# Returning the mixture's rows by one accumulating indirect transfer per tile

## The edit

The slot rows in DRAM become records of 514 values: the row, its routing weight and its token's number. The eviction takes the record's weight as its scale, and one indirect transfer with addition per tile puts the rows onto the output, which holds `t.x` from the start of the mixture. Slots that no token uses point to 128 rows behind the output. `slots_out`, the gathers, the additions on VectorE and the final stores are gone. The second choice's records lie in a tile of their own (`second`), copied by ScalarE. The ring of row tiles has 8 buffers; 4 are loaded ahead as before.

```diff
-        zeros = sb("a_zeros", [P, D])
+        zeros = sb("a_zeros", [P, RECORD])
...
+            sp.dma_start(t.normed[:, :, D + 1], io.tokens[:, 0:NB], allow_slow_non_contiguous=True).then_inc(s.tokens_in, 16)
             sp.wait_ge(zeroed, 1)
+            sp.dma_start(io.out[NB * P:NB * P + P, :], zeros[:, 0:D]).then_inc(s.out_sem, 16)
+            sp.dma_start(zeros[:, D + 1:D + 2], io.tokens[:, NB:NB + 1], allow_slow_non_contiguous=True).then_inc(misc_in, 16)
+            sp.wait_ge(misc_in, 16 * 6)
             sp.dma_start(io.slots_in.rearrange("(n p) d -> p n d", p=P),
-                         zeros[:, :].unsqueeze(1).broadcast_to([P, TILES, D])).then_inc(s.slots_zeroed, 16)
+                         zeros[:, :].unsqueeze(1).broadcast_to([P, TILES, RECORD])).then_inc(s.slots_zeroed, 16)
...
-            v.wait_ge(misc_in, 16 * 5)
+            v.wait_ge(misc_in, 16 * 6)
...
+ROWS_RING = 8
+RECORD = D + 2
...
+            sp.dma_start(second[:, :, D + 1], io.tokens[:, 0:NB], allow_slow_non_contiguous=True).then_inc(s.tokens_in, 16)
+            for b in range(NB):
+                sp.dma_start(io.out[P * b:P * (b + 1), :], t.x[:, b, :]).then_inc(s.out_sem, 16)
...
             def rows_load(k):
-                if k >= ROWS_AHEAD:
-                    sp.wait_ge(x_tr, k - ROWS_AHEAD + 1)
+                if k >= ROWS_RING:
+                    sp.wait_ge(y_added, 16 * (k - ROWS_RING + 1))
...
-            def y_store(k):
-                sp.wait_ge(y_out, k + 1)
-                sp.dma_start(io.slots_out[P * k:P * (k + 1), :], y[k % 2][:, :]).then_inc(y_sent[k % 2], 16)
...
-                if k >= 2:
-                    y_store(k - 2)
-            y_store(TILES - 2)
-            y_store(TILES - 1)
-            for b in range(NB):
-                sp.wait_ge(added, b + 1)
-                sp.dma_start(io.out[b:b + 1, :, :].rearrange("b t c -> (b t) c"), t.x[:, b, :]).then_inc(out_sem, 16)
-            sp.wait_ge(out_sem, 16 * NB)
+            sp.wait_ge(y_added, 16 * TILES)
...
-            for b in range(NB):
-                for k in range(2):
+            pool.wait_ge(s.tokens_in, 16 * 2)
+            for k, records in enumerate((t.normed, second)):
+                for b in range(NB):
+                    if k:
+                        pool.wait_ge(copied, b + 1)
                     nc.gpsimd.indirect_dma_start(
                         out=io.slots_in, out_offset=bass.IndirectOffsetOnAxis(ap=rows[:, k, b:b + 1], axis=0),
-                        in_=t.normed[:, b, :], in_offset=None, bounds_check=TILES * P - 1).then_inc(sent, 16)
...
-                    nc.gpsimd.indirect_dma_start(
-                        out=back[:, k, b, :], out_offset=None, in_=io.slots_out,
-                        in_offset=bass.IndirectOffsetOnAxis(ap=rows[:, k, b:b + 1], axis=0),
-                        bounds_check=TILES * P - 1).then_inc(got[b], 16)
+                        in_=records[:, b, :], in_offset=None, bounds_check=TILES * P - 1).then_inc(sent, 16)
+
+            pool.wait_ge(s.out_sem, 16 * (NB + 1))
+            for k in range(TILES):
+                pool.wait_ge(y_out, k + 1)
+                if k:
+                    pool.wait_ge(y_added, 16 * k)
+                token = rows_in[k % ROWS_RING][:, D + 1:D + 2].bitcast(mybir.dt.uint32)
+                nc.gpsimd.indirect_dma_start(
+                    out=io.out, out_offset=bass.IndirectOffsetOnAxis(ap=token, axis=0), in_=y[k % 2][:, :],
+                    in_offset=None, bounds_check=NB * P + P - 1, compute_op=ALU.add).then_inc(y_added, 16)
...
+            for k, records in enumerate((t.normed, second)):
+                then_wait(nc.vector.tensor_scalar(records[:, :, D], weight[:, k, :], UNSCALE, None, ALU.mult))
...
-            for b in range(NB):
-                v.wait_ge(got[b], 32)
-                for k in range(2):
-                    ins = nc.vector.scalar_tensor_tensor(out=t.x[:, b, :], in0=back[:, k, b, :],
-                                                         scalar=weight[:, k, b:b + 1], in1=t.x[:, b, :], op0=ALU.mult,
-                                                         op1=ALU.add)
...
             def y_evict(k):
                 act.wait_ge(down, k + 1)
                 if k >= 2:
-                    act.wait_ge(y_sent[k % 2], 16 * (k // 2))
-                nc.scalar.activation(y[k % 2][:, :], ps_y[k % 2][:, :], ACT.Copy, scale=UNSCALE).then_inc(y_out, 1)
+                    act.wait_ge(y_added, 16 * (k - 1))
+                nc.scalar.activation(y[k % 2][:, :], ps_y[k % 2][:, :], ACT.Copy,
+                                     scale=rows_in[k % ROWS_RING][:, D:D + 1]).then_inc(y_out, 1)
+
+            def second_copy(b):
+                act.wait_ge(normed, 2 * b + 1)
+                nc.scalar.activation(second[:, b, 0:D], t.normed[:, b, 0:D], ACT.Copy).then_inc(copied, 1)
...
             last.then_inc(g_out, 1)
+            for b in range(NB):
+                second_copy(b)
             w1_high(1, (1,))
```

More of the change, by code:

```diff
@@ L972, in _ @@
             self_deviations(nc, pool, t, s, 1)
-            pool.wait_ge(misc_in, 16 * 5)
+            pool.wait_ge(misc_in, 16 * 6)
             def mixture_deviations(d, k):
@@ L1062, in mixture_input @@
             def mixture_input(d):
-                mixture_normalise(t.normed[:, d, :], t.x[:, d, :], d, 0)
+                mixture_normalise(t.normed[:, d, 0:D], t.x[:, d, :], d, 0)
                 v.wait_ge(m_normed, 2 * d + 1)
-                mixture_variance(t.normed[:, d, :], d, 1)
+                mixture_variance(t.normed[:, d, 0:D], d, 1)
             def scale(b):
@@ L1114, in _ @@
                         v.wait_ge(g_tr, d)
-                    mixture_normalise(m_hat[:, :], t.normed[:, d, :], d, 1)
+                    mixture_normalise(m_hat[:, :], t.normed[:, d, 0:D], d, 1)
                 if b is not None and a is None:
@@ L1314, in mixture @@
                         for half in (t.cT_hi, t.cT_lo)]
-        rows_in = [sb(f"rows_in{u}", [P, D]) for u in range(ROWS_AHEAD)]
+        rows_in = [sb(f"rows_in{u}", [P, RECORD]) for u in range(ROWS_RING)]
         xT_hi, xT_lo = [[sb(f"m_xT_{half}{u}", [P, NC, P], F16) for u in range(2)] for half in ("hi", "lo")]
@@ L1319, in mixture @@
         y = [sb(f"m_y{u}", [P, D]) for u in range(2)]
-        back = sb("m_back", [P, 2, NB, D])
+        second = sb("m_second", [P, NB, RECORD])
         stats, mv, rstd = sb("m_stats", [P, 2, 6]), sb("m_mv", [P, 2, 2]), sb("m_rstd", [P, 2])
@@ L1350, in mixture @@
         w1_in, w2_in = s.w1_in, s.w2_in
-        rows_got = [sem(f"rows_got{u}") for u in range(ROWS_AHEAD)]
+        rows_got = [sem(f"rows_got{u}") for u in range(ROWS_RING)]
         w1_hi_s, w1_lo_s, w2_hi_s, w2_lo_s = s.w1_hi, s.w1_lo, sem("w2_hi_s"), sem("w2_lo_s")
@@ L1355, in mixture @@
                                                  sem("m_y_out"))
-        y_sent, got, added = [sem(f"y_sent{u}") for u in range(2)], [sem(f"got{b}") for b in range(NB)], sem("m_added")
-        out_sem = sem("out_sem")
+        y_added, copied = sem("y_added"), sem("m_copied")
         def w1_split(w, i):
@@ L1400, in rows_load @@
             def rows_load(k):
-                if k >= ROWS_AHEAD:
-                    sp.wait_ge(x_tr, k - ROWS_AHEAD + 1)
-                sp.dma_start(rows_in[k % ROWS_AHEAD][:, :], io.slots_in[P * k:P * (k + 1), :]
-                             ).then_inc(rows_got[k % ROWS_AHEAD], 16)
-            def y_store(k):
-                sp.wait_ge(y_out, k + 1)
-                sp.dma_start(io.slots_out[P * k:P * (k + 1), :], y[k % 2][:, :]).then_inc(y_sent[k % 2], 16)
+                if k >= ROWS_RING:
+                    sp.wait_ge(y_added, 16 * (k - ROWS_RING + 1))
+                sp.dma_start(rows_in[k % ROWS_RING][:, :], io.slots_in[P * k:P * (k + 1), :]
+                             ).then_inc(rows_got[k % ROWS_RING], 16)
             w1_load(2)
@@ L1446, in _ @@
             pool.wait_ge(rowed, 1)
-            for b in range(NB):
-                for k in range(2):
+            pool.wait_ge(s.tokens_in, 16 * 2)
[3 more added lines that the diff above has]
+                        pool.wait_ge(copied, b + 1)
                     nc.gpsimd.indirect_dma_start(
                         out=io.slots_in, out_offset=bass.IndirectOffsetOnAxis(ap=rows[:, k, b:b + 1], axis=0),
-                        in_=t.normed[:, b, :], in_offset=None, bounds_check=TILES * P - 1).then_inc(sent, 16)
-            for u in range(2):
-                pool.wait_ge(y_sent[u], 16 * ((TILES + 1 - u) // 2))
-            for b in range(NB):
-                for k in range(2):
-                    nc.gpsimd.indirect_dma_start(
-                        out=back[:, k, b, :], out_offset=None, in_=io.slots_out,
-                        in_offset=bass.IndirectOffsetOnAxis(ap=rows[:, k, b:b + 1], axis=0),
-                        bounds_check=TILES * P - 1).then_inc(got[b], 16)
```

(29 more changed lines are left out.)

## The computation

```python
xf = layernorm(x)
probs = softmax(layernorm(xf, ln_gamma, ln_beta) @ gate_w.T)          # 512 tokens, 8 experts
rw, sel = top_k(probs, 2)
comb = sum(one_hot(sel, 8) * rw[..., None], axis=1)
h = gelu(einsum('nc,efc->enf', xf, w1))            # 512 -> 1024
y = einsum('enf,ecf->enc', h, w2)                  # 1024 -> 512
x = x + einsum('enc,ne->nc', y, comb)
```

## The kernel as it stood

| | |
|---|---|
| median of 3 runs | 1072.74 us (1068.12 to 1072.76) |
| profiled execution, its own time | 1070.07 us |
| its span | 1068.3 us |
| busy: TensorE, VectorE, ScalarE, GpSimd | 85%, 65%, 49%, 35% |
| DMA over the span | 136.35 MB, 128 GB/s |
| mean granted TensorE clock | 0.928 |

### Profiler output for the unedited kernel

How to read it: one execution, slowest core, us unless ns; L and a number is a source line. 1 busy time by engine, 2 the same in 40 slices (tenths; PEclk the granted TensorE clock), 3 DMA queues, 4 the chain that set the end, 5 groups by cost and what they waited for, 6 DMA issues and landing times. The chain is left out here.

```text
span 1068.3 us, 24399 instructions
## 1 busy us (share of the span) xinstructions
PE 910.2 (85%) x10361; PEld 621.3 (58%) x10361; DVE 692.6 (65%) x1007; ACT 522.3 (49%) x790; POOL 376.1 (35%) x290
## 2 busy tenths in 40 slices
PE   4788999999999999999999999577856149999891
PEld 4555666766765776676676577333434147667660
DVE  4765587656677645777544455865764738899872
ACT  2432454455344554345544445423454339888870
POOL 1120466445565445665345455413310310000003
PEclk9779999999999999999999999678977569999996
DMA  9333221342121341022332112029000378999934
GB/s 325 94 83 107 63 53 34 104 130 80 44 61 44 99 139 41 23 61 61 119 101 62 26 37 61 2 72 419 13 1 5 115 309 314 371 398 411 373 114 137
DMA packets 47783, 136.35 MB, mean 128 GB/s; under 512 B 8942, under 2 KB 10734, under 8 KB 43834
## 3 DMA queue, kind: packets, MB, share of 16 engines
q1 hardware_dynamic: 46396, 130.61, 36.3%
q0 software_dynamic: 1280, 4.20, 1.2%
HBM read 97.01 MB, written 11.04 MB: 101 GB/s over the span
## 5 line engine op out<-in xcount | busy, mean ns | idle before, releaser
L400 POOL TENSOR_TENSOR acc_pool<-acc_pool,pT 128x1024 f32<-128x1024 f32 x92 | 216.6, 2355 | 170.0 <-ACT pT L649 168.3
L507 DVE TENSOR_REDUCE mpart<-ps_b 128x1 f32<-128x512 f32 x256 | 175.2, 686 | 99.9 <-PE ps_b L786 98.8
L649 ACT ACTIVATE pT<-ps_s 128x1024 f32<-128x1024 f32 x128 | 130.8, 1022 | 215.5 <-PE ps_s L808 215.2
L770 PE MATMUL ps_a<-wv_hi,cT_hi 128*128 128x128 f16 x1024 | 185.9, 221 | 0.0
L772 PE MATMUL ps_a<-wv_hi,cT_lo 128*128 128x128 f16 x1024 | 184.7, 220 | 0.0
L771 PE MATMUL ps_a<-wv_lo,cT_hi 128*128 128x128 f16 x1024 | 184.6, 219 | 0.0
L502 DVE TENSOR_TENSOR k_lo<-k_f,k_hi 128x512 f16<-128x512 f32 x64 | 71.6, 1118 | 68.1 <-ACT k_hi L633 67.8
L786 PE MATMUL ps_b<-k_stack,q_stack 98*128 98x512 f16 x256 | 98.6, 385 | 11.9 <-DMA k_stack<-k_lo 6.1
L770 PEld LDWEIGHTS ps_a<-wv_hi,cT_hi 128*128 128x128 f16 x1024 | 100.3, 98 | 12.0 <-issue 11.9
L808 PE MATMUL ps_s<-q_stack,k_stack 98*128 98x128 f16 x1024 | 99.3, 225 | 7.3 <-ACT pT L649 6.9
L771 PEld LDWEIGHTS ps_a<-wv_lo,cT_hi 128*128 128x128 f16 x1024 | 100.7, 98 | 5.9
(11 more groups left out here) (232 smaller groups left out, 1804.8 us busy)
## 6 DMA issues: line engine op xcount, KB each, us to landing
w_raw<-in_w SPq DMA_DIRECT2D x30, 2048.0 KB, 10.6
raw<-in_context SPq DMA_DIRECT2D x16, 1024.0 KB, 5.8
k_stack<-k_hi SPq DMA_DIRECT2D x256, 64.0 KB, 2.0
k_stack<-k_lo SPq DMA_DIRECT2D x128, 64.0 KB, 2.0
slots_in<-a_zeros SPq DMA_DIRECT2D x1, 3840.0 KB, 14.1
rows_in<-slots_in SPq DMA_DIRECT2D x15, 256.0 KB, 9.6
slots_out<-m_y SPq DMA_DIRECT2D x15, 256.0 KB, 9.6
q_stack<-k_stack SPq DMA_DIRECT2D x12, 128.0 KB, 2.3
```

The lines of the kernel that those rows point to most:

```text
L400: nc.gpsimd.tensor_tensor(acc_pool[:, :], pT[:, 0, :] if p == 1 else acc_pool[:, :], pT[:, p % PT, :], ALU.add).then_inc(pool_add, 1)
L507: nc.vector.tensor_reduce(mpart[:, j, kb:kb + 1], bank_b(step)[:, :], AX.X, ALU.max).then_inc(p1_max, 1)
L649: nc.scalar.activation(pT[:, p % PT, :], ps_s[:, :], ACT.Exp, scale=SM_SCALE).then_inc(exp_done, 1)
L770: nc.tensor.matmul(to, cT_hi[:, c, keys], t.wv_hi[:, c, col], start=(c == 0), stop=False)
```

## Expected

The prediction took TensorE and the DMA engines to be full inside the loop, so only the tail and front counted: 1072.7 - 15 + 1.7 + 0.3 = 1059.7 us, between 1053 and 1069 us.

## On the chip

New time over old: 0.9835, so faster.

| | before | changed |
|---|---|---|
| median of 4 runs | 1070.74 us (1068.12 to 1072.76) | 1052.64 us (1051.88 to 1054.7) |
| ratio of changed to before | | 0.9835, 95% interval 0.9804 to 0.9867 |
| span of the profiled execution | 1068.3 us | 1050.7 us |
| DMA over the span | 136.35 MB | 134.56 MB |

A forecast was written before the change was run, and what follows sets the result against it.

The forecast's parts named there:

- Inside the loop I count nothing: Loop over the tiles: no saving, as TensorE (47.97 of 50 us busy) and the DMA engines (406 GB/s) were taken as full.
- The tail: Behind the last eviction: one indirect transfer of 6 us replaces the slot return that ended 21 us behind; gives back 15 us.
- The front: Start of the last stage: four added ScalarE copies cost about 1.7 us; token loads in self attention may cost 0.3 us.
- the exponential of the routing: Routing on ScalarE: follows gT by 4.4 us or more instead of 2.7, behind four copies; costs about 1.7 us.
- the token loads: Small loads at the start of self attention: may cost 0.3 us.
- The strongest way to the other side: Loop: chained additions of 15 us against 12.1 us a tile lose 2.9 us on 13 tiles, near 1097 us; slower 0.11.

## Looking back

### Why the prediction was right about the side and short of the size

The prediction was 1059.7 us from 1072.7, that is 13.0 us less, with a range from 1053 to 1069 us. Measured were 1052.64 us, just under the range, and 18.1 us less than the 1070.74 us that the kernel before has with its fourth run. As a saving, 18.1 us lies within the 4 to 20 that the range allowed. The main cause was named rightly: the return of the slots behind the loop, eight gathers, eight additions and four stores, gave way to one transfer, and the last eviction stands 7.86 us from the end where it stood 21.65. The second cause, 8.0 us in the loop, was missed.

**The step that failed: "Inside the loop I count nothing".** It reasoned that TensorE, busy 47.97 of 50 us, and the DMA engines, at a share of 1.01, were both full, so eviction waits had nowhere to go. A chain of waits said otherwise. Before, an eviction waited for the store of two tiles back; that store was issued 13.9 us after its own eviction, because the in-order sync queue held it behind a weight load that waits for VectorE; it then took 9.6 us. One turn of the chain, from the eviction at 950.87 us to that at 974.36, is 13.9 + 9.6 = 23.5 us for two tiles, 11.7 us for one; with the stores that landed later, nine tiles took 12.2 us each, against 10.98 us of TensorE work. The changed kernel issues each transfer from GpSimd when the eviction is done, without that weight load ahead. With the kernel before given nothing but four buffers for the evicted rows, first to last eviction took 147.52 us instead of 156.67; with nothing but the store issued ahead of the weight loads, 147.51. With the whole change it took 148.63.

The wait reached TensorE, and the trace before shows it there. Its waits from 900 to 1046 us (us in total, times, longest us):

```profile
ACT m_y L1614 <- DMA slots_out<-m_y: 14.6, 9, 4.3
...
PE ps_h L1701 <- DVE m_xT_lo L1557: 7.7, 8, 2.2
```

ScalarE, held at an eviction, was late with what VectorE and then TensorE needed, and TensorE's eight waits come to 7.7 us, most of the 9.2. With four buffers it has no such wait there. So 47.97 of 50 us was not full: the 2 us left, and the 3 us left in the 50 before, were what could be won. What the eviction waits had beyond that was TensorE working ahead. Four tiles before (evictions at 950.87 and 999.36 us), and four with four buffers:

```profile
core 0: us, PE busy (x) PEld busy (x) DVE busy (x) ACT busy (x) POOL busy (x), PEclk, DMA share, GB/s
950.87:999.36 48.49, 46.45 (x533) 34.07 (x531) 44.97 (x29) 42.07 (x40) 0.00 (x0) 1.00 1.01 405
```

```profile
944.90:988.83 43.93, 43.93 (x500) 32.56 (x498) 43.09 (x29) 42.49 (x40) 0.00 (x0) 1.00 1.01 426
```

Of the 4.6 us by which the first stretch is longer, 2.0 are idle time and 2.5 are 33 matmuls more: while the eviction at 999.36 waited 2.8 us for its store, TensorE was already at the tile behind it. And a DMA share of 1.01 at 406 GB/s did not mean that no more could be moved: with four buffers the same share moved 426 GB/s.

**The tail was priced at 15 us and gave 13.8.** The forecast took 6 us from the end of the last eviction: 0.8 to wake GpSimd, 4.1 for the transfer by the gather's landing, and 1 for reading the destination, for which it had no row. It was 7.2 us. With the addition left out it was 4.7, so the addition costs 2.45 us there and not 1: 0.3 since the last transfer must wait for the one before it, and 2.1 in the transfer, 6.05 us from issue to the end against 3.92.

**The front was priced at 2.0 us and took 2.3, from partly other causes.** The four copies on ScalarE delay the exponential of the routing, the step for which 1.7 us was forecast. ScalarE's timeline of the changed kernel:

```profile
833.89 1.51 ACT L1621 ACTIVATE gT<-ps_x,affine 128x128 f32<-128x128 f32 x4 [0.75 <-PE ps_x L1656]
835.28 2.19 ACT L1615 ACTIVATE m_second<-m_normed_x 128x512 f32<-128x512 f32 x4
837.36 1.91 ACT L1590 ACTIVATE w_hi<-w_raw 128x2048 f16<-128x2048 f32 x1
839.16 0.23 ACT L1628 ACTIVATE m_prob<-m_prob 128x32 f32<-128x32 f32 x1
```

It begins 3.76 us behind gT instead of 2.68, so 1.1 us and not 1.7. The first scatter is 1.15 us later counted from the mixture's start, the first transpose 1.35. For the token loads 0.3 us was counted, and no cost of theirs is shown. VectorE waited 4.8 us for one in self attention, where it had waited 3.4 us for a load of biases. From GpSimd's clearing of the zeros to the mixture's first instruction it is 113.05 us, and was 113.09; but two other kernels with the old front took 110.05 and 111.38 us there, so a cost of up to 3 us isn't ruled out. Another 0.9 us came in the first tile, where the granted clock rises later. Stretches of 4 us that begin about 4 us after the first transpose, before and then changed; the granted clock is the number before the DMA share, 0.5 being 1.2 GHz and 1.0 being 2.4 GHz:

```profile
869.00:873.00 4.00, 4.00 (x61) 4.00 (x60) 0.00 (x0) 1.13 (x2) 0.00 (x0) 0.80 0.98 414
```

```profile
872.00:876.00 4.00, 4.00 (x42) 4.00 (x40) 0.00 (x0) 0.00 (x0) 0.00 (x0) 0.52 0.95 406
```

TensorE had been idle for 25 us in both (24.8 and 25.1). All kernels with the old front have 25.0 us from first transpose to first eviction, both with the new front have 26.0. Why the rise comes later was not tried.

**The strongest way to the other side came close.** It was that additions, each waiting for the one before, take longer than a tile and set the pace: at 15 us each, against a tile of 12.1 us, they would have made the kernel slower. The 12.1 us set the bar too high. It is the loop's 182 us over 15 tiles, with the 25 us to the first eviction in it, while the tiles that followed took 10.98 us once nothing held them. GpSimd's timeline of the changed kernel shows them falling behind:

```profile
906.67 2.42 POOL L1461 DMA_INDIRECT out<-m_y,rows_in  x1 [8.57 <-ACT m_y L1610]
...
943.00 3.56 POOL L1461 DMA_INDIRECT out<-m_y,rows_in  x1 [9.61 <-DMA out<-m_y,rows_in]
...
978.20 1.93 POOL L1461 DMA_INDIRECT out<-m_y,rows_in  x1 [9.67 <-DMA out<-m_y,rows_in]
...
1002.88 1.55 POOL L1461 DMA_INDIRECT out<-m_y,rows_in  x1 [10.97 <-DMA out<-m_y,rows_in]
1016.93 2.67 POOL L1461 DMA_INDIRECT out<-m_y,rows_in  x1 [12.51 <-DMA out<-m_y,rows_in]
```

From the third addition at 919.53 us to the tenth at 1002.88 they come every 11.9 us while the tiles come every 10.98. The distance from eviction to its addition grows from 1.5 us to 9.8 and then 11.4 us. The tenth has landed by 1016.93, and the eviction that needs its buffer begins at 1017.56. The loop ended before the backlog bound. By this lag a loop of some tiles more would have run at the additions' pace, which no run tried. What did cost time was their share of the DMA engines: ScalarE waited 0.83, 0.80 and 1.42 us for weight loads between 993 and 1008 us, the chain of the changed kernel has a weight load of 18.23 us there, and two tiles lost 1.4 and 1.1 us.

```profile
989.31 18.23 DMA w_raw<-in_w
1007.57 1.92 ACT cT_hi L1598
1009.51 4.49 DVE cT_lo L1556 x2
```

With the addition left out and the sum not formed, no tile lost time, 10.98 us each up to the thirteenth eviction, and the kernel took 1048.92 us.

The Trainium skill, "DMA: Bandwidth & Descriptors", section "Issuing engines are not separate DMA queues", says that transfers from any engine end up on the same 16 DMA engines and interleave. The trace agrees: from GpSimd's queue an addition takes 10.8 us in the median of all 15, most of them among weight loads, and 4.68 us where the loads have ended. What the other queue bought was the time of issue, which the moved store bought without it.

### What to carry to other kernels

Before calling a loop full by its busy shares, add up what its busiest engine waits for: here 7.7 us in 146, behind a busy share of 94 to 96%. Then follow the chain once around: if it comes back to the same instruction of a later tile through a buffer's release, its length over the tiles it spans is the pace, and here 11.7 to 12.2 us against TensorE's own 10.98 us per tile were worth 9.2 us. A store that releases a buffer should not stand in an in-order queue behind a load that waits for something later; moving one line gave the loop 9.2 us, a little more than the new return path's 8.0. When transfers are chained one behind the other, compare the distance of their issues with the tile's time and see whether the lag grows: a loop may end before the backlog shows in the total.

### What the runs showed of the hardware

- An accumulating indirect transfer of 256 KB took about 26 us of DMA engine time, the same without addition about 11, with 144 packets against 80; with the addition its median landing in a loop full of weight loads was 10.8 us instead of 9.4, and the tail behind the last eviction 7.2 us instead of 4.7.
- A DMA share of 1.01 stood beside 406 GB/s in one kernel and 426 GB/s in another over the same 50 us. So a share of 1.01 does not show that the rate is at its top.
- Five profiled executions cleared the zeros of self attention between 711.47 and 714.60 us, with nothing changed ahead of that, and the three kernels with the old front reached the mixture between 821.52 and 825.89 us. Differences of a few us are read from intervals inside the trace.
